# Places of buffers at multiples of 256 bytes, and a later turn of the next x, in a state-space and FFN layer

### What is the reference?

```python
def mamba2(u, ...):                                   # u: [1, 2048, 512]
    zxbcdt = u @ in_proj_w.T                           # 512 -> 2*1024 + 2*128 + 16
    z, xBC, dt = split(zxbcdt); dt = softplus(dt + dt_bias)
    xBC = silu(conv_b + sum(conv_w[:, k] * pad(xBC)[:, k:k + l] for k in range(4)))
    x, Bm, Cm = split(xBC)                             # 16 heads of 64, state 128
    dA = dt * -exp(A_log); dA_cs = cumsum(dA, within a chunk)
    Y_diag = einsum(Cc, Bc, exp(segment sums, lower triangle), x * dt)
    states = einsum(Bc, exp(dA_cs[-1] - dA_cs), x * dt)
    prev   = scan over chunks: carry * exp(dA_cs[-1]) + states
    Y_off  = einsum(Cc, prev, exp(dA_cs))
    y = (Y_diag + Y_off + x * D_skip) * silu(z)
    y = y * rsqrt(mean(y * y) + 1e-5) * norm_w
    return y @ out_proj_w.T                            # 1024 -> 512

def ffn(x):
    h = silu(x @ w_gate) * (x @ w_up)                  # 512 -> 2048
    h = of every 4 neighbours keep the 2 largest in magnitude
    return h @ w_down                                  # 2048 -> 512

sa, ca, ga, sb, cb, gb = silu(c) @ wmod                # six rows of 512
ga, gb = sign * max(|.|, 0.25)
x = x + ga * mamba2(layernorm(x) * (1 + ca) + sa, ...)
x = x + gb * ffn(layernorm(x) * (1 + cb) + sb)
```

### Which lines change?

Three things move. In the mixer a buffer "edge" is put at the right end, so that the tables and the out-projection's weights, and all that is laid over them, begin at multiples of 256 bytes; at the start of the build the right end lies at byte 229344, which is 224 past a multiple, and the left end at byte 16481. The small buffers eps, neghalf and modcol are allocated ahead of the square ones and of modrow, and the 32 columns of dt leave the rows of win_h, so that each of the four rows of win_h has 2304 columns in place of 2336; its total size stays. For that, the first piece of the weights is rounded by two activations in place of one. In the scan, the sum of squares and the turn of the next x come behind all eight tiles of the out-projection.

```diff
--- before.py
+++ after.py
@@ -47,6 +47,7 @@
 RING = 3
 PIECE = 1024
 TAPS = 4
+LINE = 256
 LATER_ROWS = (2, 5, 3, 4)
 SUMS = (0, 1, 3, 4)
 REPEATS = 32
@@ -96,6 +97,7 @@
 
     def __init__(self, nc, sb):
 
+        sb("edge", [P, nc.sbuf_top % LINE // 4])
         self.wo_l = sb("wo_l", [P, CT, D], F32R)
         self.wo_l_at = nc.sbuf_top
         self.wo_h = sb("wo_h", [P, CT, D], F32R)
@@ -128,14 +130,14 @@
         x1_dram = nc.dram_tensor("x1_scratch", [NCH, P, D], F32).ap()
         gT_dram = nc.dram_tensor("gT_scratch", [2, NCH, P, D], F32).ap()
 
+        eps = sb("eps", [P, TT])
+        neghalf = sb("neghalf", [P, TT])
+        modcol = sb("modcol", [P, 4, KT])
         ident = sb("ident", [P, P])
         upto = sb("upto", [P, P])
         after = sb("after", [P, P])
         ones = sb("ones", [P, P])
-        eps = sb("eps", [P, TT])
-        neghalf = sb("neghalf", [P, TT])
         modrow = sb("modrow", [P, 6, D])
-        modcol = sb("modcol", [P, 4, KT])
         dt = sb("dt", [P, NCH, NH])
         ps = ctx.enter_context(nc.psum_tensor("ps", [P, 8, 512], F32))
 
@@ -227,7 +229,9 @@
         def sb(name, shape, dt=F32):
             return sb0(name, shape, dt, st)
 
-        win_h = sb("win_h", [P, KT, DIN + NH], F32R)
+        win_high = sb("win_h", [P, KT * (DIN - NH) + KT * 2 * NH], F32R)
+        win_h = win_high[:, 0:KT * (DIN - NH)].rearrange("p (k c) -> p k c", k=KT)
+        win_dt = win_high[:, KT * (DIN - NH):].rearrange("p (k c) -> p k c", k=KT)
         win_l = sb("win_l", [P, KT, DIN - NH], F32R)
         tables_at = min(mx.seg_rows_at, mx.seg_cols_at)
         raw = over("win_raw", [P, RAW, KT, WP], tables_at)
@@ -451,8 +455,8 @@
                     dve.wait_ge(sem("win_high"), i + 1)
                     cols = kept(i)
                     if i == 0:
-                        dve.tensor_tensor(win_h[:, :, DIN:DIN + NH], raw[:, 0, :, WP - NH:WP],
-                                          win_h[:, :, DIN - NH:DIN], ALU.subtract)
+                        dve.tensor_tensor(win_dt[:, :, NH:2 * NH], raw[:, 0, :, WP - NH:WP], win_dt[:, :, 0:NH],
+                                          ALU.subtract)
                     dve.tensor_tensor(win_l[:, :, cols], raw[:, i % RAW, :, 0:cols.stop - cols.start], win_h[:, :, cols],
                                       ALU.subtract)\
                        .then_inc(sem("win_low"), 1)
@@ -623,7 +627,10 @@
 
                 def round_weights(i):
                     act.wait_ge(sem(f"win_loaded{i % RAW}"), 16 * (i // RAW) + 16)
-                    act.activation(win_h[:, :, piece(i)], raw[:, i % RAW, :, :], ACT.Copy)\
+                    cols = kept(i)
+                    if i == 0:
+                        act.activation(win_dt[:, :, 0:NH], raw[:, 0, :, WP - NH:WP], ACT.Copy)
+                    act.activation(win_h[:, :, cols], raw[:, i % RAW, :, 0:cols.stop - cols.start], ACT.Copy)\
                        .then_inc(sem("win_high"), 1)
 
                 def modulate(b, i):
@@ -804,8 +811,10 @@
                             if first:
                                 pe.wait_ge(sem("p_h_split"), kt + 1 + 2)
                             high, low = rhs[kt]
-                            pe.matmul(acc_bank[0], win_h[:, kt, DIN + NH - P:DIN + NH], high, start=(kt == 0), stop=False)
-                            last = pe.matmul(acc_bank[0], win_h[:, kt, DIN + NH - P:DIN + NH], low, start=False, stop=(kt == KT - 1))
+                            end = KT * (DIN - NH) + (kt + 1) * 2 * NH
+                            with_dt = win_high[:, end - P:end]
+                            pe.matmul(acc_bank[0], with_dt, high, start=(kt == 0), stop=False)
+                            last = pe.matmul(acc_bank[0], with_dt, low, start=False, stop=(kt == KT - 1))
                         last.then_inc(sem("product_ready"), 1)
                         return
                     three_pass(pe, acc_bank[j % 4],
@@ -1349,12 +1358,11 @@
                     pe.wait_ge(sem("y_low"), c + 1)
                     parts = [(y_h[:, t, :], y_l[:, t, :], mx.wo_h[:, t, :], mx.wo_l[:, t, :]) for t in range(CT)]
                     bank = last_out_bank if isinstance(c, int) and c == NCH - 1 else out_bank
-                    three_pass(pe, bank, parts[:6], stop=False)
+                    three_pass(pe, bank, parts, stop=True).then_inc(sem("out_ready"), 1)
                     pe.wait_ge(sem("squares_summed"), c + 1)
                     pe.matmul(ss_ps, ysum[:, :], ones[:, 0:1], start=True, stop=True).then_inc(sem("rms_ready"), 1)
                     if nxt:
                         turn_x(c + 2, r)
-                    three_pass(pe, bank, parts[6:], start=False).then_inc(sem("out_ready"), 1)
 
                 def turn_x1(c, r):
```

### What does the profiler show before the change?

One profiled execution on the slowest core, in us unless ns is written; L12 is line 12 of the kernel. 1 busy time (PEld: TensorE's weight loads), 2 busy tenths in 40 slices (PEclk: granted clock), 3 DMA queues, 4 the chain that ended last, 5 costly groups with the idle time before them and its releaser, 6 DMA issues.

```text
span 1079.7 us, 14913 instructions
## 1 busy us (share of the span) xinstructions
PE 1018.9 (94%) x4885; PEld 806.0 (75%) x4885; DVE 735.7 (68%) x1142; ACT 434.5 (40%) x793; POOL 125.6 (12%) x178
## 2 busy tenths in 40 slices
PE   5989999997899999999688999999999999999998
PEld 3757888885577767766477888888888888888886
DVE  5955949593677887787446667476774748757466
ACT  3443525364556765675233323232232332323221
POOL 1100040000244334324100000000000000000000
PEclk8999999998899999999889999999999999999999
DMA  7761443225233443344660103020352501202001
GB/s 247 225 194 49 136 158 107 58 69 187 97 134 117 144 165 124 127 162 137 234 215 18 61 0 117 0 81 36 97 175 78 194 0 39 78 0 97 0 1 79
DMA packets 74767, 114.26 MB, mean 106 GB/s; under 512 B 5104, under 2 KB 46064, under 8 KB 74736
## 3 DMA queue, kind: packets, MB, share of 16 engines
q1 hardware_dynamic: 66176, 88.71, 25.0%
q0 software_dynamic: 8560, 25.17, 6.9%
HBM read 78.20 MB, written 35.65 MB: 105 GB/s over the span
## 4 chain that ended last, share of the span: by engine, by line
PE 48%; DVE 2%; ACT 0%; issue 0%; DVEq 0%; ACTq 0%
PE ps L89 16%; PE ps L91 16%; PE ps L90 16%; DVE hs_l L1614 0%; DVE hid L1609 0%; ACT hs_h L1550 0%; DVE hid L1632 0%; DVE gu_l L1564 0%; DVE top L1587 0%; DVE first L1589 0%; DVE low L1588 0%; ACT gu_h L1526 0%; DVE both L1592 0%; DVE acc L1622 0%; ACT mag L1531 0%
## 5 line engine op out<-in xcount | busy, mean ns | idle before, releaser
L89 PE MATMUL ps<-gT_h,gu_h 128*128 128x512 f32 x512 | 201.0, 393 | 10.3 <-DVE gu_l L1564 6.8
L90 PE MATMUL ps<-gT_l,gu_h 128*128 128x512 f32 x512 | 200.4, 392 | 0.0
L91 PE MATMUL ps<-gT_h,gu_l 128*128 128x512 f32 x512 | 200.4, 391 | 0.0
L1632 DVE TENSOR_TENSOR hid<-sg,ps 128x512 f32<-128x512 f32 x64 | 43.9, 687 | 143.8 <-PE ps L91 95.6
L89 PEld LDWEIGHTS ps<-gT_h,gu_h 128*128 128x128 f32 x512 | 97.0, 189 | 31.2 <-issue 7.1
L89 PE MATMUL ps<-hT_h,win_h 128*128 128x512 f32 (+1 forms) x288 | 117.4, 408 | 0.1
L91 PE MATMUL ps<-hT_h,win_l 128*128 128x512 f32 (+1 forms) x288 | 114.3, 397 | 0.0
L90 PE MATMUL ps<-hT_l,win_h 128*128 128x512 f32 (+1 forms) x288 | 114.0, 396 | 0.0
L90 PEld LDWEIGHTS ps<-gT_l,gu_h 128*128 128x128 f32 x512 | 97.0, 189 | 20.3
L91 PEld LDWEIGHTS ps<-gT_h,gu_l 128*128 128x128 f32 x512 | 96.8, 189 | 20.3
L1550 ACT ACTIVATE hs_h<-hid 128x512 fp32r<-128x512 f32 x64 | 39.6, 630 | 169.1 <-DVE hid L1609 92.9
(11 more groups left out here) (205 smaller groups left out, 1751.9 us busy)
## 6 DMA issues: line engine op xcount, KB each, us to landing
xz_scratch<-stage SPq DMA_DIRECT2D x72, 256.0 KB, 2.3
ffn_raw<-w_gu SPq DMA_DIRECT2D x32, 512.0 KB, 3.2
xz<-xz_scratch SPq DMA_DIRECT2D x16, 640.0 KB, 4.7
xz<-xz_scratch SPq DMA_DIRECT2D x16, 512.0 KB, 3.6
ffn_raw<-w_down SPq DMA_DIRECT2D x16, 512.0 KB, 4.1
win_raw<-w_in SPq DMA_DIRECT2D x8, 580.0 KB, 5.8
wm<-w_mod POOLq DMA_DIRECT2D x4, 1024.0 KB, 6.6
xres<-x SPq DMA_DIRECT2D x16, 256.0 KB, 3.0
```

Source lines behind the costliest of these rows:

```text
L89: pe.matmul(out, lh, rh, start=(start and i == 0), stop=False)
L90: pe.matmul(out, lh, rl, start=False, stop=False)
L91: last = pe.matmul(out, ll, rh, start=False, stop=(stop and i == n - 1))
L1632: dve.tensor_tensor(hid[:, j, :], sg[:, j % 2, :], up_bank[j % 2], ALU.mult)\
```

### How fast was the old version?

| | before |
|---|---|
| median of three runs | 1080.87 us |
| the profiled execution | 1081.31 us, span 1079.7 us |
| TensorE matmul busy | 1018.9 us (94%), 4885 instructions |
| TensorE weight load busy | 806.0 us (75%) |
| VectorE busy | 735.7 us (68%) |
| ScalarE busy | 434.5 us (40%) |
| mean granted clock | 0.978 |

### Did it help?

Run time went up by 1.5%.

The changed kernel took 1097.34 us (median of 5 runs, 1096.65 to 1097.92) against 1080.87 us (median of 5 runs, 1079.68 to 1081.07); the ratio is 1.0151, with a 95% interval from 1.0139 to 1.0163. The profiled execution took 1097.34 us, span 1095.7 us.

A forecast was written before the change was run, and what follows sets the result against it. The prediction took TensorE to bound the kernel where the change acts: 1080.9 - 4.5 (state wait) - 1.2 (re-entry) - 1.5 (places) = 1073.7 us, given as 1074 us, 8 in 10 between 1067 and 1081.

The forecast's parts named there:

- the sum's chain would end in time: Out-projection: the mean of squares starts later, yet its chain should still end about when the product did; no size given.
- The strongest way to slower: Scan: x turned 1.4 us later, TensorE losing 1 us at state or states products in 14 chunks; 1087.7 us; slower 0.11.
- The premise that TensorE bounds the scan: Scan: TensorE idles briefly and often, and every microsecond there not given back moves the end.
- the savings named: Scan, from the later turn of the next x: 4.5 us of waiting for the state and 1.2 us of re-entry.
- The wait for the state: Ahead of the next x's transposes: 5.7 us waiting for VectorE's state, nearly all covered by six matmuls; 4.5 us counted.
- The re-entry: First matmul behind the transposes holds the next back 0.32 against 0.23 us; 0.09 us saved in 14 chunks, 1.2 us.
- The places: Operands at multiples of 256 bytes: out-projection 1.9 us, projection and transposes 1 us, together discounted to 1.5 us.

### Why was the prediction wrong?

- **The cause.** The kernel became 1.5% slower because TensorE's sum of squares came 1.3 us later in each chunk and its turn of the next x 1.0 us later (counted from the first matmul of the out-projection), and both feed queues that had no room. With the late order alone, on the old places, the kernel took 1105.3 us against 1081.4; with the places alone moved, 1077.6 us. With the sum alone put back between the sixth and the seventh tile the changed kernel took 1085.3 us: of the 19.7 us between the changed kernel and the places alone, putting the sum back removes 12.0, and 7.7 stay with the late turn. The two are not independent: with the turn alone put back the kernel took 1125.0 us, more than with both late, since the sum then stands behind the turn as well, and TensorE's granted clock fell in seven of twelve rounds.
- **The step that failed: that the sum's chain would end in time.** I wrote that the mean of squares starts later but its chain should still end about when the product did. Already that missed: in one chunk the factor rms was ready at 431.51 us, 1.3 us after the last matmul of the product ended (430.19), and VectorE's x1 (the sum of the scaled product and the old x) waited 0.52 us for it. And I followed the chain only to x1. It goes on: on GpSimd, in program order, rms, 1.9 us of fading the state, 1.9 us of weighting x and the inversion of x1's deviation, then ScalarE's centring, then TensorE's turn of x1. Before, the centring ended 0.18 us ahead of its use. In the changed kernel TensorE waits 2.05 us for it in each round, 35.0 us in all (5.7 before), and the round from one turn of x1 to the next grew from 15.74 to 17.09 us. Twelve such rounds took 204.96 us in place of 188.66, which is 16.3 us.
- **The strongest way to slower had the source and about the price of the smaller part of the loss, and the wrong place.** I had a wait of 1 us at the state or states products, 1087.7 us in all, from the late copy of x. With the turn of x alone late the kernel took 1085.3 us, and the delay did run through that copy and GpSimd's weighting, but it showed as a wait of 1.17 us a round ahead of the turn of x1. The waits for the centring grew by 15.1 us in that kernel (5.7 to 20.8), against the 14 us that I had priced. The late sum, which costs more, was not in that case at all, and I gave slower only 0.11.
- **The premise that TensorE bounds the scan, so that what it saves moves the end, was wrong.** With faster matmuls and the old order the round stayed at 15.74 us, and the wait for VectorE's state grew from 5.7 to 6.8 us. The round is a loop through both engines: the turn of x and six matmuls on TensorE (2.6 us from the end of the state to x1), then 13.1 us of VectorE almost without gaps, from x1 to the end of the next state.
- **Of the savings named, one was real but smaller than counted, one was not there, and none reached the end.** The wait for the state fell by 2.7 us and not by 4.5: 3.0 of its 5.7 us were a single wait ahead of the first full round, which stayed. The wait for yoff fell by 4.5 us. The re-entry, counted as 1.2 us, gave next to nothing: with the late order alone, on the old places, the 24 matmuls took 5.71 us in one piece (412.81 to 418.52), against 4.25 and 1.48 us in two. TensorE's busy time fell by 5.9 us. The wait for the centring grew by 29.3 us, and 29.3 - 2.7 - 4.5 - 5.9 gives 16.2 us, against the 16.0 us by which the span grew.
- **The places were under-counted in the projection, over-counted in the out-projection.** I counted 1.5 us in all, about 2 of it for the out-projection before a discount. Measured alone they gave 3.8 us. Matmuls of the projection came every 227.8 ns in place of 232.5, which for 864 is 4.1 us. With the right end alone moved, the out-projection's matmuls were just as fast (228.9 ns), but the kernel took 1082.0 us, no change. I had taken it that only the odd rows of win_h move there; ident and modrow move as well.
- **A part of the chain was lengthened by engines in each other's way.** In the changed kernel y took 1046 ns on average against 696 before, and the first small inversion 550 against 181 (the groups stand below). In one chunk of the changed kernel, a y beside the weighting took 1.76 us (434.04 to 435.80), the weighting ended at 435.24, and the inversion that followed at 435.21 took 0.63 us in place of 0.18. The Trainium skill says in "SBUF — State Buffer", section "Who interferes with whom", that a VectorE instruction with two SBUF inputs contends with a GpSimd instruction that reads SBUF, and that one waits out the other. The trace agrees: y (both inputs in SBUF) was stretched to 1.76 us, while dx, which takes one input from PSUM, took 0.69 us beside the same weighting.

VectorE in that chunk, x1 first:

```profile
431.62 0.75 DVE L1214 SCALAR_TENSOR_TENSOR x<-ps,rms,xres 128x512 f32<-128x512 f32 x1 [0.52 <-POOL rms L1064]
...
433.32 0.69 DVE L1162 TENSOR_TENSOR dx<-ps,dx 128x512 f32<-128x512 f32 x1
434.04 1.76 DVE L1170 TENSOR_TENSOR y<-dx,xz 128x512 f32<-128x512 f32 x1
```

What stays open: how the 12.0 us of the late sum divide between GpSimd's queue, VectorE's queue and the stretched y. Putting the sum back does not take away the stretched inversion, which still took 554 ns on average; with the turn alone put back it took 0.63 us in the chunk read, so either late step brings it about. With the inversion moved ahead of the weighting, and both late steps kept, the kernel took 1090.2 us, so that this order in GpSimd's queue is worth 7.2 us. The round, 16.48 us, was then set through VectorE: TensorE waited up to 1.3 us a round for yoff, with a y of 1.82 us ahead of it. Without the collision that y would be 1.1 us shorter, by an estimate from its 0.69 us elsewhere; a kernel without it was not tried.

The groups of y, before and after, and of the first inversion:

```profile
L1161 DVE TENSOR_TENSOR y<-dx,xz 128x512 f32<-128x512 f32 x32 | 22.3, 696 | 2.0 <-DVE dx L1153 1.1
...
L1041 POOL TENSOR_TENSOR rstd_s<-mv_s,eps 128x1 f32<-128x1 f32 x16 | 2.9, 181 | 7.5 <-DVE mv_s L1191 7.5
```

```profile
L1170 DVE TENSOR_TENSOR y<-dx,xz 128x512 f32<-128x512 f32 x32 | 33.5, 1046 | 2.0 <-DVE dx L1162 1.1
...
L1050 POOL TENSOR_TENSOR rstd_s<-mv_s,eps 128x1 f32<-128x1 f32 x16 | 8.8, 550 | 5.6 <-DVE mv_s L1200 5.6
```

### What carries over to other kernels?

Before a small producer is moved behind a block of work, follow its result through every in-order queue to the next use on the same engine, and read there how early it arrives, since a step with no wait in the profile can have 0.18 us of room. In a pipelined loop a busy share of 94% does not make an engine the bound: find the closed round, and count only savings that lie in it. Two moves in one edit are tried one by one, and their gains need not add up: here the places alone gained 3.8 us (0.36%) and the order alone lost 23.9 us (2.2%), but with the late order the places gained 8.0 us.

### What was not expected of the hardware?

- The place of an operand in SBUF changed the rate of float32 matmuls of 512 columns at a granted clock of 1.00. Out-projection matmuls started every 233.1 ns with the moving tiles of wo 224 bytes past a multiple of 256, and every 228.9 ns at a multiple, when only the right end was moved (wo, the segment tables and what is laid over them). FFN matmuls, whose places did not change, stayed at 226.7 ns in each trace (600 to 680 us). The place is not all: in the kernel before, ten FFN matmuls from 548.06 us on started every 232 ns, at the same places as those that came every 227 ns later.
- In the projection the passes with win_l, whose place did not change, sped up with those of win_h (232.9 to 228.6 ns from the start of a win_l matmul to the next start, with the places alone). Which of the buffers moved on the left does this was not tried.
- With the sum behind both the turn and all eight tiles, the granted clock of TensorE fell to 0.50 from 420 to 422 us, and in the same way in seven of twelve rounds, with idle gaps of 2.3 us a round ahead of the turn of x1. With gaps of 2.05 us it stayed at 1.00 from 300 to 520 us in the changed kernel, and fell in one chunk (0.66 from 512.6 to 517.0 us) where the order alone was changed. That the gap is what brings it down is not shown.
